# Scores from row strips of eight heads split in place, and far keys through a summed and turned state

## The edit

- The projections of eight heads stay in SBUF: the high and the low part are written in place, and a score is formed by three accumulated matmuls (high with high, low query with high key, high query with low key) over the 16 or 32 rows of one head. Four heads lie in four row strips of the array. For the second four heads of a unit, keys are multiplied by 0 or 1 a row by GpSimd. The trip through DRAM is gone. The 1 is added as the bias of ScalarE's square.
- Work is cut into "quads" of 512 columns for four heads, five a group for the near keys: keys of the same half of the sequence. ScalarE squares a quad in two instructions.
- Queries of the second half meet the keys of the first half through a state: GpSimd forms 153 products of a key's terms, TensorE sums them with the values over 512 keys, VectorE copies, TensorE turns them, VectorE copies again. The query side is formed as squares of sums of two terms, by a matmul with a constant matrix: quad number 2 and a block `over` of 512 columns for the 25 features beyond 128.
- Values and keys by token of the next batch are projected within the loop. VectorE and GpSimd square nothing.

```diff
+TERMS = 1 + FEAT
+SHIFTS = FEAT // 2
+TERMS_AGAIN = TERMS + SHIFTS
+PAIRS = SHIFTS * TERMS
+FEATURES = PAIRS + TERMS
+OVER = FEATURES - P
...
-        STAGES = 2
-        hi, lo = ([sb(f"{n}{k}", [P, T], F32R) for k in range(STAGES)] for n in ("hi", "lo"))
-
-        ROWS = 1 + 3 * FEAT
-        TILE_ROWS = P // 2
-        row_tiles = [slice(n * TILE_ROWS, n * TILE_ROWS + ROWS) for n in range(2)]
-        q_rows, k_rows = ([sb(f"{n}_rows{k}", [P, HPG // 2, T], F32R) for k in range(2)] for n in "qk")
-        probs = [sb(f"probs{n}", [P, HPG, T - min(TILE_ORDER[n::RING]) * P]) for n in range(RING)]
+        far_bias = sb("far_bias", [P, 2])
+        second = sb("second", [P, 1])
+        far_sums_in, far_sums = sb("far_sums_in", [P, 4, P]), sb("far_sums", [P, 4, P], F32R)
+        sums_of_two, sums_over = far_sums[:, 0:2, :], far_sums[:, 2:4, :]
+        own_head = sb("own_head", [P, HPG, OVER])
+
+        FAR_TILES = NT // HALVES
+        row_tiles = [slice(STRIP * h, STRIP * (h + 1)) for h in range(HPG)]
+        q_hi, q_lo, k_hi, k_lo = ([sb(f"{n}{k}", [P, T], F32R) for k in range(2)] for n in ("q_hi", "q_lo", "k_hi", "k_lo"))
+        k_hi_second, k_lo_second = sb("k_hi_second", [P, T], F32R), sb("k_lo_second", [P, T], F32R)
+        probs = [sb(f"probs{n}", [P, HPG, BANK]) for n in range(RING)]
+        over = sb("over", [P, BANK])
...
+        k_tok = [sb(f"k_tok{k}", [P, GROUPS, FAR_TILES * HPG, TERMS_AGAIN]) for k in range(2)]
+        k_half = [sb(f"k_half{k}", [P, GROUPS, FAR_TILES * HPG]) for k in range(2)]
+        own_factor = sb("own_factor", [P, FAR_TILES * HPG, TERMS])
+        features = sb("features", [P, FAR_TILES * HPG, FEATURES])
+        state_turn = sb("state_turn", [P, P])
+        over_turn = sb("over_turn", [P, HPG, STRIP])
+        state = [sb(f"state{k}", [P, 2, P]) for k in range(2)]
...
+        FAR = 2
+        QUADS = (((0, 0, 512),), ((1, 128, 256), (3, 384, 128), (1, 384, 128)), (), ((4, 512, 512),), ((2, 256, 256), (6, 768, 256)),
+                 ((5, 640, 256), (7, 896, 128), (5, 896, 128)))
+        DIAGONALS = (1, 2, 0, 1, 2, 2)
...
+        USERS = [("q", 0), ("k", 0), ("values", 0), ("tok", 0), ("before", 0)]
         for g in range(N_GROUPS):
-            for m in range(N_BLOCKS):
-                USERS += [("block", N_BLOCKS * g + m), *jobs_after(g, m)]
+            quad = lambda q: [("quad", (g, q, pair)) for pair in range(HPG // 2)]
+            USERS += [*quad(0), *(("out", b) for b in finished_batch(g)), *quad(1), *(("k", n) for n in next_unit(g)), *quad(FAR),
+                      ("over", g), *(("values", b) for b in next_batch(g)), *quad(3),
+                      *(("q", n) for n in next_unit(g)), *(("tok", b) for b in next_batch(g)), *quad(4), *(("before", b) for b in next_batch(g)),
+                      *quad(5), *(("turn", b) for b in finished_batch(g))]
...
-            def parts_to_dram(n):
...
-            def rows(g):
...
+            def score(g, q):
+
+                for pair in range(HPG // 2):
+                    slot_free(pe, "quad", (g, q, pair))
+                if q == 0:
+                    pe.wait_ge(low_done, rows_to(g))
+                    if g % UNIT_GROUPS:
+                        pe.wait_ge(second_done, 2 * (g // UNIT_GROUPS + 1))
+                unit = g // UNIT_GROUPS % 2
+                to = 0
+                for tile, start, width in QUADS[q]:
+                    for term in range(3):
+                        for h in range(HPG):
+                            pair, bank = divmod(h, 2)
+                            out = slot_of("quad", (g, q, pair))
+                            here, key_hi, key_lo = rows_of_keys(g, h)
+                            keys = (key_hi, key_hi, key_lo)[term][here, tile * P:(tile + 1) * P]
+                            queries = (q_hi, q_lo, q_hi)[term][unit][here, start:start + width]
+                            mm = nc.tensor.matmul(out[:, bank * BANK + to:bank * BANK + to + width], keys, queries, start=(term == 0), stop=(term == 2))
+                    to += width
                 mm.then_inc(scores_ready, 1)
 
-            def project_next(g):
-                for which in jobs_of(g, "parts"):
-                    slot_free(pe, "parts", which)
-                    project(slot_of("parts", which), which)
+            def score_far(g):
+
+                unit, place = g // UNIT_GROUPS % 2, g % UNIT_GROUPS
+                for pair in range(HPG // 2):
+                    slot_free(pe, "quad", (g, FAR, pair))
+                for term, part in enumerate((q_hi, q_lo)):
+                    for h in range(HPG):
+                        pair, bank = divmod(h, 2)
+                        here, _, _ = rows_of_keys(g, h)
+                        mm = nc.tensor.matmul(slot_of("quad", (g, FAR, pair))[:, halves[bank]], sums_of_two[here, place, :],
+                                              part[unit][here, halves[1]], start=(term == 0), stop=(term == 1))
+                mm.then_inc(scores_ready, 1)
+
+            def score_over(g):
+                unit, place = g // UNIT_GROUPS % 2, g % UNIT_GROUPS
+                slot_free(pe, "over", g)
+                for term, part in enumerate((q_hi, q_lo)):
+                    mm = nc.tensor.matmul(slot_of("over", g)[:, halves[0]], sums_over[:, place, :], part[unit][:, halves[1]],
+                                          start=(term == 0), stop=(term == 1))
+                mm.then_inc(scores_ready, 1)
+
+            def sum_states(g):
+
+                gi = g % GROUPS
+                pe.wait_ge(features_done, 2 * g + 2)
+                pe.wait_ge(strips_done, g + 1)
+                if g >= 1:
+                    pe.wait_ge(sums_read[1], g)
+                for t in range(FAR_TILES):
+                    for h in range(HPG):
+                        mm = nc.tensor.matmul(sums[row_tiles[h], BANK:BANK + FEATURES], v_strips[:, t, HPG * gi + h, :], features[:, t * HPG + h, :],
+                                              start=(t == 0), stop=(t == FAR_TILES - 1), tile_position=(0, STRIP * h))
+                mm.then_inc(state_summed, 1)
+
+            def turn_states(g):
+
+                pe.wait_ge(state_out, 2 * g + 1)
+                if g == 0:
+                    pe.wait_ge(rec["w_in"], len(REC_LOADS) * LOADED)
+                nc.tensor.transpose(sums[:, BANK + 2 * P:BANK + 3 * P], state_turn[:, :], rec["identity"][:, :])
+                nc.tensor.transpose(sums[:, BANK + 3 * P:BANK + 4 * P], over_turn[:, :, :].rearrange("p h f -> p (h f)"),
+                                    rec["identity"][:, :]).then_inc(state_summed, 1)
+
+            def add_values(g, q):
+
+                gi = g % GROUPS
+                if q == 0:
+                    pe.wait_ge(strips_done, g + 1)
+                    if g >= 1:
+                        pe.wait_ge(sums_read[0], g)
+                pe.wait_ge(masked, masks_to(g, q))
+                to = 0
+                for tile, start, width in QUADS[q]:
+                    for h in range(HPG):
+                        mm = nc.tensor.matmul(sums[row_tiles[h], start:start + width], v_strips[:, tile, HPG * gi + h, :],
+                                              of_quad(g, q)[:, h, to:to + width], start=(tile == 0), stop=(tile == 2 or (tile, start) == (5, 896)),
+                                              tile_position=(0, STRIP * h))
+                    to += width
+                    if tile == 2:
+                        mm.then_inc(first_half_done, 1)
+                mm.then_inc(quads_used, 1)
+
+            def add_far(g):
+
+                pe.wait_ge(squared, over_squares_to(g))
+                pe.wait_ge(state_out, 2 * g + 2)
+                for h in range(HPG):
+                    nc.tensor.matmul(sums[row_tiles[h], halves[1]], state[g % 2][:, 0, row_tiles[h]], of_quad(g, FAR)[:, h, :], start=True, stop=False,
+                                     tile_position=(0, STRIP * h))
+                for h in range(HPG):
+                    mm = nc.tensor.matmul(sums[row_tiles[h], halves[1]], state[g % 2][:, 1, row_tiles[h]], over[:, :], start=False, stop=False,
+                                          tile_position=(0, STRIP * h))
+                mm.then_inc(quads_used, 1)
...
                 at(g, score, 0)
+                at(g, product_out)
+                at(g - 1, add_values, 5)
                 at(g, score, 1)
-                at(g - 1, add_step, 6, 0)
-                at(g - 1, add_step, 5, 1)
-                at(g, score, 2)
+                for n in next_unit(g):
+                    project_rows("k", n)
+                at(g, add_values, 0)
+                at(g, score_far)
+                at(g, sum_states)
+                at(g, add_values, 1)
+                at(g, score_over)
+                for b in next_batch(g):
+                    project_values(b)
+                at(g, turn_states)
                 at(g, score, 3)
-                at(g - 1, add_step, 6, 1)
```

(227 more changed lines are left out.)

504 lines of the change are left out of this document (176 added, 328 removed).

## The program it belongs to

```python
q = taylor_feature_map(hidden @ Wq.T)      # [1, x/RRD, x_i*x_i/(RD*R2), x_i*x_j/RD]
k = taylor_feature_map(hidden @ Wk.T)
kv = jnp.cumsum(k[..., None, :] * v[..., :, None], axis=2)
y = jnp.einsum('bhtD,bhtdD->bhtd', q, kv)
denom = jnp.sum(q * jnp.cumsum(k, axis=2), axis=-1, keepdims=True) + EPS
y = (y / denom).transpose(0, 2, 1, 3).reshape(b, t, 128) @ Wo.T
```

## Baseline

| what | value |
|---|---|
| median of 3 executions | 573.67 us (573.22 to 594.58) |
| span of the profiled execution, slowest core | 572.3 us |
| spans of its 8 cores | 562.3 to 572.3 us |
| TensorE matmul busy | 504.9 us (88%) |
| TensorE weight load busy | 275.1 us (48%) |
| VectorE busy | 408.4 us (71%) |
| ScalarE busy | 444.5 us (78%) |
| GpSimd busy | 178.0 us (31%) |

### Its profile

How to read it: one execution, slowest core, us unless ns; L and a number is a source line. 1 busy time by engine, 2 the same in 40 slices (tenths; PEclk the granted TensorE clock), 3 DMA queues, 4 the chain that set the end, 5 groups by cost and what they waited for, 6 DMA issues and landing times. The chain is left out here.

```text
span 572.3 us, 10567 instructions; the slowest of 8 cores (562.3 to 572.3 us)
## 1 busy us (share of the span) xinstructions
PE 504.9 (88%) x3500; PEld 275.1 (48%) x3500; DVE 408.4 (71%) x982; ACT 444.5 (78%) x756; POOL 178.0 (31%) x223
## 2 busy tenths in 40 slices
PE   4854999999999999999999998994899999995775
PEld 1621333333344333343334344453688788884554
DVE  2512466457878488875887759648799999987676
ACT  1443899999988999989998953953599899984564
POOL 9000122002221022210222101105676676756334
PEclk9957999999999999999999998997699999997898
DMA  7999888888988879888795137000000000000000
GB/s 193 228 138 223 206 176 173 174 130 166 177 167 154 141 170 200 174 114 178 106 146 72 19 69 241 2 1 0 0 2 2 2 1 2 1 2 1 0 2 18
DMA packets 22264, 56.76 MB, mean 99 GB/s; under 512 B 6209, under 2 KB 8642, under 8 KB 21954
## 3 DMA queue, kind: packets, MB, share of 16 engines
q1 hardware_dynamic: 22178, 56.03, 49.7%
q10 hardware_dynamic: 32, 0.07, 0.1%
HBM read 34.84 MB, written 17.04 MB: 91 GB/s over the span
## 5 line engine op out<-in xcount | busy, mean ns | idle before, releaser
L576 ACT ACTIVATE att_probs<-att_slot 128x1024 f32<-128x1024 f32 (+2 forms) x296 | 255.8, 986 | 20.4 <-PE att_slot L435 19.0
L473 PE MATMUL att_sums<-att_probs,att_v_strips 128*32 128x512 f32 (+3 forms) x1536 | 153.5, 498 | 0.0
L435 PE MATMUL att_slot<-att_q_rows,att_k_rows 49*128 49x512 f32 (+3 forms) x768 | 120.1, 400 | 17.4 <-DMA att_k_rows<-parts 7.6
L738 DVE SCALAR_TENSOR_TENSOR att_probs<-att_probs,att_causal 128x256 f32<-128x256 f32 x192 | 100.2, 559 | 31.5 <-ACT att_probs L576 31.2
L435 PEld LDWEIGHTS att_slot<-att_q_rows,att_k_rows 49*128 49x128 f32 x768 | 60.1, 189 | 129.9 <-ACT att_probs L576 82.1
L841 POOL TENSOR_TENSOR att_probs<-att_probs 128x1024 f32<-128x1024 f32 (+1 forms) x24 | 44.2, 1841 | 228.2 <-DVE att_probs L732 228.2
L473 PEld LDWEIGHTS att_sums<-att_probs,att_v_strips 128*32 128x32 f32 x1536 | 34.7, 109 | 49.7 <-issue 31.8
L646 DVE SCALAR_TENSOR_TENSOR att_lo<-att_slot,att_hi 128x1024 fp32r<-128x1024 f32 x16 | 19.6, 1224 | 36.8 <-ACT att_hi L561 36.8
L732 DVE COPY att_probs<-att_slot 128x1024 f32<-128x1024 f32 (+1 forms) x24 | 22.9, 955 | 23.5 <-PE att_slot L435 23.5
L561 ACT ACTIVATE att_hi<-att_slot 128x1024 fp32r<-128x1024 f32 x16 | 16.4, 1025 | 28.9 <-PE att_slot L391 17.3
L707 DVE TENSOR_TENSOR y_strips<-att_sums,att_before 128x512 f32<-128x512 f32 x32 | 21.9, 688 | 13.6 <-PE att_sums L473 13.6
(11 more groups left out here) (253 smaller groups left out, 864.4 us busy)
## 6 DMA issues: line engine op xcount, KB each, us to landing
att_q_rows<-parts SPq DMA_DIRECT2D x96, 128.0 KB, 4.4
att_k_rows<-parts SPq DMA_DIRECT2D x96, 128.0 KB, 7.0
parts<-att_hi SPq DMA_DIRECT2D x16, 512.0 KB, 4.2
parts<-att_lo SPq DMA_DIRECT2D x16, 512.0 KB, 6.0
den<-in_xT SPq DMA_DIRECT2D x4, 512.0 KB, 8.2
rec_x_in_tok<-in_x SPq DMA_DIRECT2D x4, 512.0 KB, 6.6
num<-y_strips SPq DMA_DIRECT2D x63, 32.0 KB
den<-y_strips SPq DMA_DIRECT2D x63, 32.0 KB
```

The source lines that it names most:

```text
L435: mm = nc.tensor.matmul(slot[:, to:to + queries.stop - queries.start], k_rows[gi % 2][rows, h, keys], q_rows[gi % 2][rows, h, queries], st ...
L473: mm = nc.tensor.matmul(sums[STRIP * h:STRIP * h + STRIP, from_:to], v_strips[:, j, HPG * gi + h, :], probs[i % RING][:, h, from_ - lo_:to ...
L576: nc.scalar.activation(probs_of(m), scores_of(g, m), ACT.Square).then_inc(squared, 1)
L738: nc.vector.scalar_tensor_tensor(diag, diag, 1.0, causal[:, None, :].to_broadcast([P, n_heads_of(m), P]), ALU.add, ALU.mult).then_inc(prob ...
```

## Forecast, written ahead of the run

The prediction took TensorE, busy 99% at full clock, to bound the kernel, with ScalarE behind at 94%. It summed 573.7 - 12 - 7 + 8 = 562.7 us and predicted 562 us, range 532 to 594.

## Measured

Change in run time: +16.8%.

| what | before | after |
|---|---|---|
| median | 581.54 us (4 executions, 573.22 to 594.58) | 674.57 us (4 executions, 666.21 to 679.8) |
| ratio | 1 | 1.168 (95% interval 1.157 to 1.180) |
| profiled execution, slowest core | 572.3 us | 664.2 us |
| from the first score to the last value product | 34.2 to 332.6 us | 27.6 to 424.5 us |

The kernel is 17% slower.

What follows compares the result with a forecast made beforehand.

Steps and rivals of the forecast that it cites:

- TensorE's work, 17.6 us a group: Attention after the change: TensorE's summed score, value, state, turning and projection work for one of sixteen groups, 17.6 us.
- Scores were put at 7.0 us: Near scores of a group on TensorE: 7.0 us, taken between 4.6 with loads hidden and 9.4 for 120 loads.
- the list of terms: TensorE per group: scores 7.0, far and over scores 1.2, near values 4.8, far 1.9, states 1.2, turning 0.5, token/value projections 1.0 us.
- The price of a score pair, 0.31 us: TensorE's scores: a 512-column pair costs 0.92/3 = 0.31 us, read from the profile of the kernel before.
- Loads hidden: TensorE's near scores: if loads hide, three products of 2560 columns in four row strips take 4.6 us a group.
- Waits of 0.7 us a group for the slot handover: Scoring waits for a square of about 1 us each time; 0.7 us added, making 18.3 us a group, +8 us in all.
- a quad that takes two of three PSUM slots: Scores in attention: a quad needs two of three PSUM slots, so scoring waits for ScalarE's square; 0.7 us a group.
- VectorE and GpSimd have room, so neither binds: Attention: VectorE busy 67.5 and GpSimd 12.7 of 100 us before, so neither was expected to bind; no time added.
- The start, -12 us and -7 us: Before and around the first scores: -12 us for dropping the trip through DRAM, -7 us for start-up stalls that go too.
- The -7 us of early stalls: TensorE's other 10 us of idling before scores: 7 us counted as start-up stalls that go, -7 us.

## Review

### Why the prediction was wrong

The forecast was 562 us, slightly faster, within 532 to 594 us; the kernel took 17% more than before, some 97 us.

**The main cause.** TensorE's work hardly grew; its waiting did. In attention its busy time at full clock is 280 us before and 288 us after, but it idles 63 us instead of 12, and at a granted clock of 0.86 instead of 0.97 its busy time is 47 us longer than its work instead of 9. A kernel that keeps all of TensorE's instructions, but halves ScalarE's squares, leaves GpSimd's products of pairs out after the first group and moves two steps in the fixed orders, took 597 us instead of 672, with TensorE idle 22 us in attention. (It leaves out work of the other two engines that the result needs, so it shows the cause and is no kernel to use.) Each quad of scores passes from TensorE to ScalarE to VectorE and back in fixed orders, and TensorE has too little other work in hand to cover another engine's delay.

Point by point:

- *TensorE's work, 17.6 us a group.* The total came out, 288 / 16 = 18.0 us, but in part by luck: two errors offset each other. Scores were put at 7.0 us; they took 5.4 (101 us of busy time in attention at a granted clock of 0.86). The projections of queries and keys, 2.0 us a group (37.5 us at 0.86), were not in the list of terms. The price of a score pair, 0.31 us, came from a row of 0.92 us for six products that ran at a granted clock of 0.76; at 1.00 the kernel before takes 0.73 us for the same six (at 123.70 us), or 0.24 us a pair. Loads hidden was the better bound: in the kernel after, twelve 512-column products took 0.97 us at full clock, four following four by 0.23 us. For 128 columns it was 0.11 us, no less than the 0.11 to 0.12 us for 256, so below 256 columns something other than the columns sets the pace; whether that is the loads stays open. The Trainium skill, TensorE: Matmul & The Clock Gate, section Why this matters for your kernels, gives 3.07 times for four tiles of 32 rows and 512 columns. That figure no run here shows, but four products in four strips follow each other as fast as two in two strips did before (0.23 us and 0.24 us), so the trace agrees that four strips work side by side.
- *Waits of 0.7 us a group for the slot handover.* This is the step that failed. A group took 24.8 us on average, not 18.3: 3.9 us idle and 2.9 us of lower clock on top of the 18.0. The wait that was named, scores for a PSUM slot that a square sets free, came to 5.0 us in all, 0.3 us a group. What was put at nothing was larger: value products waiting for VectorE's masks 22.2 us, the turn of the state waiting for VectorE's copy 23.3 us, value products waiting until VectorE had read the sums 5.7 us. The sum took the work of the busiest engine and a small margin, where the path is a round through four engines. ScalarE at 14.6 us of 24.8 is not at its limit, and yet halving its squares gave 32 us.
- *The mechanism that was named, a quad that takes two of three PSUM slots, is a small part at most.* With scores handed over pair by pair the kernel took 674 us instead of 672, with 25 us more work for TensorE in it and 17 us less idle time.
- *VectorE and GpSimd have room, so neither binds.* Wrong in its conclusion. GpSimd was busy 35% of attention, but its 4.36 us product of pairs stopped VectorE's operations with two inputs in SBUF: a 0.69 us mask took up to 3.2 us, a 0.29 us multiply up to 3.97 us. With that product left out after the first group the kernel took 638 us, 34 us less. Room in an average says nothing of what two engines share.
- *What was not looked at: the order of VectorE's steps.* The copy of the next values stood ahead of the copy of the state in VectorE's order and waited for a projection, up to 4.7 us; TensorE's waits for the copy of the state add up to 23 us. With that copy moved behind the copy of the turned state, and the turn behind the next scores, the kernel took 646 us, 25 us less.
- *The start, -12 us and -7 us.* The first score came at 27.6 instead of 34.2 us, so -7 us instead of -12, in part as a scan of VectorE over seven elements, for which TensorE stood, took 3.82 us beside GpSimd's product (0.17 us in the kernel before). The -7 us of early stalls went under in the new ones.
- *The clock.* The forecast took full clock as given. It fell to 0.85 between 100 and 300 us, where before it was 1.00 with TensorE busy 99%. It went with the gaps: with four more matmuls ahead of each quad of near keys, whose results nobody uses, it rose to 0.92, and the kernel took 10 us more, as they cost 38 us of work.

Open: 22 us stay between the kernel with all three waits shortened and the one before. There TensorE still idles 22 us and loses 21 us to the clock, and which of the two leads was not separated. A version with the scores of two quads under way ahead of the values wasn't tried, nor one with more PSUM slots.

### What to carry to other kernels

When a change takes an engine off its limit, the sum of the busiest engine is only a floor: follow one block through all its engines in program order, and add the waits where an instruction that nobody needs yet stands ahead of one that others wait for. A long GpSimd instruction over SBUF is a possible stop for VectorE's two-operand work, so place it beside VectorE's reads of PSUM (six such copies kept their 0.42 us here), or count its length as VectorE's; cutting it into short ones wasn't tried. Busy time times granted clock is a measure of work: if it is unchanged between two kernels, the loss is in waits and in the clock that goes with them. And read the price of an instruction from rows at full clock.

### What the runs showed of the hardware

- Four products of 16 or 32 rows in four row strips, each with its own load of 128 columns, followed each other at 0.11 us for 128 columns, 0.11 to 0.12 us for 256 and 0.23 us for 512 at full clock. At 512 columns that is the pace of two products in two strips in the kernel before.
- A VectorE scan over seven elements (0.17 us before) took 3.82 us beside a GpSimd product of 2176 elements, and a mask of 512 elements 3.19 us (0.69 us alone); both have two inputs in SBUF. Copies out of PSUM beside the same product kept their 0.42 us.
- TensorE's granted clock went from 1.00 to 0.85 between 100 and 300 us, with its busy share going from 99% to 84%, and to 0.92 at 87% with matmuls whose result is not used.
